# Expert rows scattered onto a copy of the tokens, and a sorting table made by one-hot products

### Which function is being tuned?

```python
h = h + _L0_ffn_ref(_layernorm(h, axis=-1), ...)   # 8 experts, each token takes its top 2
h = h + _L1_attn_ref(_layernorm(h, axis=-1), ...)
h = h + _L1_ffn_ref(_layernorm(h, axis=-1), ...)   # 16 experts, each takes its top 256 tokens
h = h + _L2_attn_ref(_layernorm(h, axis=-1), ...)
h = h + _L2_ffn_ref(_layernorm(h, axis=-1), ...)
h = h + _L3_attn_ref(_layernorm(h, axis=-1), ...)
h = h + _L3_ffn_ref(_layernorm(h, axis=-1), ...)   # 8 experts, each token takes its top 1
return h

# _L0_ffn_ref
topk_vals, topk_idx = jax.lax.top_k(router_logits, TOP_K)
routing_weights = jax.nn.softmax(topk_vals, axis=-1)
h = jax.nn.gelu(jnp.einsum('th,efh->etf', xf, Wi) + bi[:, None, :], approximate=False)
expert_out = jnp.transpose(jnp.einsum('etf,ehf->eth', h, Wo) + bo[:, None, :], (1, 0, 2))
out = jnp.einsum('tk,tkh->th', routing_weights, jnp.take_along_axis(expert_out, topk_idx[:, :, None], axis=1))
```

### Which lines change?

`yd` begins as a copy of `R.h` instead of zeros, so the expert rows are added onto the tokens themselves. `add_rows` is gone: the last thing `expert_blocks` does is to issue the load of `yd` into `R.h` in four pieces, with a semaphore for each; the next stage's statistics wait for their piece. In the last stage the table is copied from DRAM to the output in DRAM instead. In `dispatch` the table in DRAM is replaced by products on TensorE: for each of the N = 16 or 32 groups of 128 entries, a one-hot matrix of the row in its slot (128x128) times a one-hot matrix of the column that holds the token's number and its score (128 x 2C, with C = 48 or 32 columns), all summed in one PSUM bank. Empty slots get their spare row by an addition. `choose` stores `R.h` to `yd` after the shared expert's rows are in it.

```diff
@@ normalise @@
                 def stats(g):
+                    if R.due:
+                        dve.wait_ge(R.back[g], R.due)
                     for t in range(4 * g, 4 * g + 4):
@@ ffn0, ffn1 and ffn3 (there with out=R.out) @@
-        add_rows(nc, R, "f0a", yd)
@@ expert_blocks, SyncE @@
+                sp.wait_ge(s.sum, 1)
+                if out is None:
+                    for g in range(TILES // 4):
+                        sp.dma_start(R.h[:, 4 * g:4 * g + 4], dst[g * BLK:(g + 1) * BLK].rearrange("(t p) d -> p t d", p=P)).then_inc(R.back[g], 16)
+                    R.due += 16
+                else:
+                    sp.dma_start(out.rearrange("(p t) d -> p (t d)", p=P), dst[0:TOK].rearrange("(p t) d -> p (t d)", p=P)).then_inc(s.out, 16)
+                    sp.wait_ge(s.out, 16)
@@ expert_blocks, GpSimd @@
                 pool.wait_ge(sst[(NBLK - 1) % 2], 32 * ((NBLK - 1) // 2 + 1))
+                nc.gpsimd.sem_inc(s.sum, 1)
@@ dispatch, SyncE @@
-                sp.dma_start(tab, I["empty"][0:NBLK * ROWS]).then_inc(s.tab, 16)
                 sp.dma_start(xd[0:TOK].rearrange("(t p) d -> p t d", p=P), R.xn[:]).then_inc(s.x, 16)
+                sp.dma_start(yd[0:TOK].rearrange("(t p) d -> p t d", p=P), R.h[:]).then_inc(s.x, 16)
                 sp.wait_ge(s.z, 1)
-                sp.dma_start(yd[0:TOK].rearrange("(t p) d -> p t d", p=P), zero[:]).then_inc(s.x, 16)
...
-                sp.wait_ge(s.sc, 16 * K * TILES)
-                sp.dma_start(sorted_[:], tab.rearrange("(b p) c -> p b c", p=P)).then_inc(s.ld, 16)
@@ dispatch, GpSimd (zero is now [P, RT, D], an eighth of the old tile; a few small iotas more) @@
-                for k in range(K):
-                    for t in range(TILES):
-                        nc.gpsimd.indirect_dma_start(tab, bass.IndirectOffsetOnAxis(ap=slot[:, k, t:t + 1], axis=0),
-                                                     pair[:, k, t], None).then_inc(s.sc, 16)
@@ dispatch, TensorE @@
+                pe.wait_ge(s.put, 1)
+                for j in range(N):
+                    pe.wait_ge(s.at, j // TILES + 1)
+                    last = nc.tensor.matmul(po[:, 0:2 * C], at[:, j], put[:, j].rearrange("p a c -> p (a c)"),
+                                            start=(j == 0), stop=(j == N - 1))
+                last.then_inc(s.done, 1)
@@ dispatch, VectorE (the block table, past, wf and which, now stands behind this) @@
-                nc.vector.tensor_copy(slot[:], sf[:]).then_inc(s.slot, 1)
-                dve.wait_ge(s.ld, 16)
-                nc.vector.tensor_copy(ids[:], sorted_[:, :, 0])
-                nc.vector.tensor_copy(score[:], sorted_[:, :, 1].bitcast(F32))
+                own.link(nc.vector.tensor_copy(slot[:], flat(sf[:])))
+                for k, op in enumerate((ALU.bitwise_and, ALU.bitwise_and, ALU.logical_shift_right)):
+                    own.mark(nc.vector.tensor_tensor(cut[:, k], slot[:], bits[:, k:k + 1].broadcast_to([P, N]), op))
+                own.settle()
+                own.link(nc.vector.tensor_copy(cutf[:], cut[:]))
+                own.mark(nc.vector.tensor_tensor(val[:], flat(token[:]), cutf[:, 1], ALU.subtract))
+                own.link(nc.vector.tensor_tensor(to[:], every(col[:], N), each(cutf[:, 2], C), ALU.is_equal))
+                nc.vector.tensor_tensor(put[:, :, 0], to[:], each(val[:], C), ALU.mult)
+                for k in range(K):
+                    here = slice(k * TILES, (k + 1) * TILES)
+                    last = nc.vector.tensor_tensor(put[:, here, 1], to[:, here], each(takes[k][1], C), ALU.mult)
+                last.then_inc(s.put, 1)
+                for k in range(K):
+                    here = slice(k * TILES, (k + 1) * TILES)
+                    nc.vector.tensor_tensor(at[:, here], every(lane[:], TILES), each(cutf[:, 0, here], P),
+                                            ALU.is_equal).then_inc(s.at, 1)
...
+                dve.wait_ge(s.done, 1)
+                nc.vector.tensor_tensor(ids[:], po[:, 0:C], flat(empty[:]), ALU.add)
+                nc.vector.tensor_copy(score[:], po[:, C:2 * C])
@@ choose, SyncE @@
-                sp.wait_ge(s.z, 1)
-                sp.dma_start(yd.rearrange("(t p) d -> p t d", p=P), zero[:]).then_inc(s.x, 16)
...
+                sp.wait_ge(s.acc, TILES)
+                sp.dma_start(yd.rearrange("(t p) d -> p t d", p=P), R.h[:]).then_inc(s.x, 16)
                 sp.wait_ge(s.x, 32)
@@ program @@
+        if on("f3"):
+            return
         with phase(nc, "out", "d") as (block, s):
```

More of the change, by code:

```diff
@@ L1276, in expert_blocks @@
 def expert_blocks(nc, R, tag, NBLK, F, up, down, act_fn, glu, src, ids, score, dst, bias=None, which=None,
-                  rounded=False):
+                  rounded=False, out=None):
     FC = F // P
@@ L1313, in expert_blocks @@
         with phase(nc, tag, "w0", "w1", "x0", "x1", "tr", "xt", "up", "gate", "hid", "down", "ev",
-                   "st0", "st1", "stored", "ro") as (block, s):
+                   "st0", "st1", "stored", "ro", "sum", "out") as (block, s):
             sx, sw, sst = (s.x0, s.x1), (s.w0, s.w1), (s.st0, s.st1)
@@ L1464, in dispatch @@
     K = len(takes)
+    N = K * TILES
+    C = NBLK * RT
     I32 = mybir.dt.int32
-    tab = nc.dram_tensor(tag + "_tab", [NBLK * ROWS, 2], U32).ap()
     with Mem(nc, tag) as m:
@@ L1483, in dispatch @@
         sf = m.sb("sf", [P, K, TILES])
[L1484 to L1487, removed]
+        slot = m.sb("slot", [P, N], I32)
+        bits = m.sb("bits", [P, 3], I32)
+        cut = m.sb("cut", [P, 3, N], I32)
+        cutf = m.sb("cutf", [P, 3, N])
+        token = m.sb("token", [P, K, TILES])
+        val = m.sb("val", [P, N])
+        lane = m.sb("lane", [P, P])
+        col = m.sb("col", [P, C])
+        empty = m.sb("empty", [P, NBLK, RT])
+        at = m.sb("at", [P, N, P])
+        to = m.sb("to", [P, N, C])
+        put = m.sb("put", [P, N, 2, C])
+        zero = m.sb("zero", [P, RT, D])
         pp = m.ps("before", [P, 512])
         pn = m.ps("number", [P, 512])
-        with phase(nc, tag, "c", "io", "one", "mask", "mm", "z", "x", "v", "tab", "slot", "sc", "ld") as (block, s):
+        po = m.ps("sorted", [P, 512])
+        with phase(nc, tag, "c", "io", "one", "mask", "mm", "z", "x", "v", "at", "put", "done") as (block, s):
             @block.sync
@@ L1493, in _ @@
                 sp.dma_start(below[:], I["below"]).then_inc(s.c, 16)
-                sp.dma_start(tab, I["empty"][0:NBLK * ROWS]).then_inc(s.tab, 16)
                 sp.dma_start(xd[0:TOK].rearrange("(t p) d -> p t d", p=P), R.xn[:]).then_inc(s.x, 16)
+                sp.dma_start(yd[0:TOK].rearrange("(t p) d -> p t d", p=P), R.h[:]).then_inc(s.x, 16)
                 sp.wait_ge(s.z, 1)
-                sp.dma_start(yd[0:TOK].rearrange("(t p) d -> p t d", p=P), zero[:]).then_inc(s.x, 16)
-                sp.dma_start(xd[TOK:TOK + ROWS].rearrange("(q p) d -> p q d", p=P), zero[:, 0:RT]).then_inc(s.x, 16)
-                sp.dma_start(yd[TOK:TOK + ROWS].rearrange("(q p) d -> p q d", p=P), zero[:, 0:RT]).then_inc(s.x, 16)
-                sp.wait_ge(s.sc, 16 * K * TILES)
-                sp.dma_start(sorted_[:], tab.rearrange("(b p) c -> p b c", p=P)).then_inc(s.ld, 16)
+                sp.dma_start(xd[TOK:TOK + ROWS].rearrange("(q p) d -> p q d", p=P), zero[:]).then_inc(s.x, 16)
+                sp.dma_start(yd[TOK:TOK + ROWS].rearrange("(q p) d -> p q d", p=P), zero[:]).then_inc(s.x, 16)
                 sp.wait_ge(s.x, 64)
@@ L1506, in _, with iota @@
             def _(pool):
[L1507 to L1510, removed]
-                for k in range(K):
[L1512 to L1516, removed]
-                for k in range(K):
-                    for t in range(TILES):
-                        nc.gpsimd.indirect_dma_start(tab, bass.IndirectOffsetOnAxis(ap=slot[:, k, t:t + 1], axis=0),
-                                                     pair[:, k, t], None).then_inc(s.sc, 16)
+                def iota(out, pattern, base=0, step=0):
+                    nc.gpsimd.iota(out, pattern, base=base, channel_multiplier=step,
+                                   allow_small_or_imprecise_dtypes=True).then_inc(s.io, 1)
+                iota(lim[:], [[ROWS, 8]])
+                iota(blk[:], [[1, NBLK]])
+                nc.gpsimd.memset(zero[:], 0.0).then_inc(s.z, 1)
+                iota(lane[:], [[1, P]])
+                iota(col[:], [[1, C]])
+                iota(empty[:], [[0, NBLK], [P, RT]], base=TOK, step=1)
+                for k in range(K):
+                    iota(token[:, k], [[P, TILES]], base=-TOK, step=1)
             @block.tensor
@@ L1542, in flat, with each, every @@
                     return ap.rearrange("p t e -> p (t e)")
+                def each(ap, width):
+                    return ap.unsqueeze(2).broadcast_to([P, ap.shape[1], width])
+                def every(ap, n):
+                    return ap.unsqueeze(1).broadcast_to([P, n, ap.shape[1]])
```

(35 more changed lines are left out.)

### What does the profiler show before the change?

One profiled execution on the slowest core, in us unless ns is written; L12 is line 12 of the kernel. 1 busy time (PEld: TensorE's weight loads), 2 busy tenths in 40 slices (PEclk: granted clock), 3 DMA queues, 4 the chain that ended last, 5 costly groups with the idle time before them and its releaser, 6 DMA issues. The chain is left out here.

```text
span 3558.6 us, 64585 instructions
## 1 busy us (share of the span) xinstructions
PE 2793.8 (79%) x24854; PEld 1952.8 (55%) x24854; DVE 1822.5 (51%) x3479; ACT 1069.3 (30%) x1765; POOL 1185.1 (33%) x979
## 2 busy tenths in 40 slices
PE   5777299688678879958789997778887788766396
PEld 5456289645564569945679994633323233323395
DVE  6364200165732442223657761217988899896122
ACT  2232034200212101122333322125455555543021
POOL 3000445351001113300036650004655566564253
PEclk9867599898776669979999998778889999998598
DMA  5000166410001025510000003001111111110364
GB/s 131 13 2 6 45 156 167 118 25 1 2 9 53 0 76 148 148 46 1 2 3 5 4 8 85 4 13 42 42 41 40 42 45 42 42 44 13 78 157 125
DMA packets 103179, 180.01 MB, mean 51 GB/s; under 512 B 27302, under 2 KB 66906, under 8 KB 99514
## 3 DMA queue, kind: packets, MB, share of 16 engines
q1 hardware_dynamic: 79914, 154.72, 15.6%
q0 software_dynamic: 23040, 22.09, 3.3%
HBM read 153.37 MB, written 23.48 MB: 50 GB/s over the span
## 5 line engine op out<-in xcount | busy, mean ns | idle before, releaser
L2205 POOL TENSOR_TENSOR ms_H<-ms_H,ms_Cs 128x512 f32<-128x512 f32 x384 | 487.7, 1299 | 380.5 <-DVE ms_H L2405 380.5
L2277 PE MATMUL ms_y<-ms_H,ident 128*128 128x512 f32 x768 | 407.1, 644 | 101.6 <-POOL ms_H L2205 91.8
L2342 ACT ACTIVATE ms_dA<-ms_dt,ms_A 128x504 f32<-128x504 f32 x384 | 266.1, 710 | 220.1 <-DVE ms_H L2405 216.5
L2277 PEld LDWEIGHTS ms_y<-ms_H,ident 128*128 128x128 f32 x768 | 135.7, 196 | 353.6 <-POOL ms_H L2205 281.0
L2405 DVE TENSOR_TENSOR_SCAN ms_H<-ms_dA,ms_x 128x512 f32<-128x512 f32 x256 | 296.9, 1200 | 16.0 <-ACT ms_dA L2342 15.8
L1134 POOL TENSOR_TENSOR nw_T<-nw_N,nw_i 128x384 f32<-128x384 f32 x192 | 188.6, 1014 | 101.2 <-DVE nw_N L1248 94.4
L2399 DVE TENSOR_TENSOR ms_x<-ms_w,ms_du 128x512 f32<-128x512 f32 x256 | 163.7, 685 | 49.8 <-PE ms_w L2243 47.9
L1381 PE MATMUL f1e_u<-f1e_xT,f1e_wu 96*128 96x256 f32 x768 | 170.8, 383 | 0.9 <-ACT f1e_xT L1407 0.9
L1381 PEld LDWEIGHTS f1e_u<-f1e_xT,f1e_wu 96*128 96x128 f32 x768 | 147.1, 192 | 21.0 <-issue 1.3
L2405 DVE TENSOR_TENSOR_SCAN ms_H<-ms_dA,ms_w 128x512 f32<-128x512 f32 x128 | 152.5, 1192 | 0.0
L1207 ACT ACTIVATE nw_Q<-nw_p 128x384 f32<-128x384 f32 x192 | 94.4, 492 | 185.5 <-PE nw_p L1153 185.5
(11 more groups left out here) (475 smaller groups left out, 5351.1 us busy)
## 6 DMA issues: line engine op xcount, KB each, us to landing
ms_Cs<-ms_C SPq DMA_DIRECT2D x128, 256.0 KB, 3.2
f1e_wu<-in_f_up SPq DMA_DIRECT2D x16, 1152.0 KB, 7.4
f0e_wu<-in_f_up SPq DMA_DIRECT2D x24, 576.0 KB, 4.0
f0e_wd<-in_f_down SPq DMA_DIRECT2D x24, 576.0 KB, 5.6
f3e_wu<-in_f_up SPq DMA_DIRECT2D x16, 768.0 KB, 5.4
f1e_wd<-in_f_down SPq DMA_DIRECT2D x16, 576.0 KB, 8.4
tok_xt<-in_x SPq DMA_DIRECT2D x16, 480.0 KB, 4.2
f3e_wd<-in_f_down SPq DMA_DIRECT2D x16, 384.0 KB, 5.8
```

The costliest lines, as they stand in the source:

```text
L2205: nc.gpsimd.tensor_tensor(H[:, q % RD], H[:, q % RD], Cs[:, n % RC], ALU.mult).then_inc(s.hc, 1)
L2277: nc.tensor.matmul(py[c][:], R.ident[:], H[:, (n * DC + c) % RD], start=False, stop=(n == NS - 1)).then_inc(s.yy, 1)
L2342: nc.scalar.activation(seqs(dA[:, q % RA])[:, :, 1:], seqs(dts[:, b, c])[:, :, 1:], ACT.Exp, scale=A[:, c, n:n + 1]).then_inc(s.ea, 1)
```

### How fast was the old version?

| what | us |
|---|---|
| median time of three runs | 3559.86 |
| profiled execution: its time, its span | 3560.41, 3558.6 |
| TensorE busy over the span | 2793.8 (79%) |
| first sorting phase: first instruction, first gather of the next phase | 385.0, 442.1 |
| last sorting phase: first instruction, first gather of the next phase | 3317.0, 3354.8 |
| one scatter of the table by GpSimd (32 and 16 of them), idle between two | 0.96, 0.30 |
| cast of the mask in the last sorting phase; memset by GpSimd at the same time | 2.69, 2.65 |
| loads of `yd` issued | 696.8, 1550.3, 3540.3 |
| store of the output issued | 3551.5 |
| TensorE's granted clock, 385 to 452 us and 475 to 550 us | 0.50, 1.00 |
| TensorE's granted clock, 550 to 690 us | 0.99 |

### What was predicted before the run?

The kernel was taken as a serial chain of stages with barriers. Gains of 25 (first sorting), 18 (last sorting), 15 (stage ends) and 9 (kernel's end) sum to 67 us: 3560 - 67 = 3493 us, range 3480 to 3508.

### Faster or slower?

Faster: a run takes 2.3% less time than it did.

The changed kernel takes 3480.03 us (median of four runs, 3476.8 to 3485.78) against 3563.14 us before; the ratio is 0.9769 with a 95% interval of 0.9748 to 0.9790.

What follows compares the result with a forecast made beforehand.

Steps and rivals of the forecast that it cites:

- the changed steps lie in series with the rest: Whole kernel: nearly all that changes lies on the serial path; the expert blocks, about 250 us a stage, keep their work.
- VectorE's part of the sorting: First sorting: 1536 + 3072 columns, and 2048 before TensorE starts, take 7.3 us, plus 1 us of small steps.
- TensorE's part in the first sorting: First sorting: 64 passes with 96 columns take 14 us, estimated from 64 small passes that took 11.9 us.
- The short memset and the moved block table: Last sorting: 3 us more gained, as the memset no longer holds VectorE's mask cast and the block table moves behind.
- the table itself: Last sorting: building the table takes 13 us for 28.6, a gain of 15 us.
- The ends of the first two expert stages: From the load's issue to the next statistics, 11.5 us fall to about 4, gaining 7.5 us twice, 15 in all.
- The kernel's end: After the last expert stage: 18 us from the load's issue become one DRAM copy of about 9 us, gaining 9.
- The store of the tokens to the table: Copying the tokens to the table replaces a store of zeros of the same size and costs nothing.
- the four terms given for the first sorting: First sorting: VectorE 7.3 us, small steps 1, TensorE 14 and evicting 1, given as 24 us for 48.5, gain 25.
- the three stretches of expert blocks: Expert blocks of all stages: taken as roughly 740 us together; 10% slower would cancel the gain.
- The rival that a busier TensorE would cost the expert blocks clock: Expert blocks: 10% slower from lower granted clock, giving 3567 us; strongest way to end slower, chance of slower 0.01.

### Why was the prediction right, and its gain 16 us too small?

The main cause of the 83 us is the sorting table. In the old kernel GpSimd scattered 32 and 16 groups of 128 slots one by one, 1.26 us from start to start, with TensorE, VectorE and ScalarE idle; 48.3 and 28.4 us passed between the slots and the table. The one-hot products need 18.0 and 12.5. With the scatters alone put back into the changed kernel, the time went from 0.9769 to 0.9901 of the old one: 47 us of the 83. The two phases in the traces say 31.0 + 17.8 = 48.8. The other part of the gain, 38.7 us in the traces, lies at the ends of the three expert stages: 26.6 of it stays when the loads and the last copy are issued behind the expert blocks' phase, as in the old kernel (there is still no addition and no separate store), and 12.1 comes from their earlier issue.

The direction was right for the reason given, work taken off a serial path, and one step of the sum failed, at the ends of the stages. That the time fell inside its range of 3480 to 3508 us was luck: the median is 3480.03, and two of four executions lie below 3480.

Point by point:

- That the changed steps lie in series with the rest: right. The first stage's expert blocks took 245.3 us before and 245.6 after from first gather to last scatter, so what left the sorting left the total.
- VectorE's part of the sorting, reckoned from columns at 3.36 us per 3072: right. 8.3 us were forecast to the first product and 8.6 passed.
- TensorE's part in the first sorting, 14 us for 64 passes, scaled up by columns from router products of 8 columns at a mean clock of 0.59: too large. It took 9.2 us. The granted clock was 0.50 for the first 4 us and 1.00 from 406.1 us on. In the last sorting the clock stayed at 0.50, and 32 passes took 7.1 us where 7 were forecast. The columns did not set the time: at 0.50 a pass took 0.21 to 0.22 us with 8 columns (the router products after the change, 64 in 13.8 us), with 64 (the last sorting) and with 96 (the first 4 us of the first sorting), and at 1.00 about 0.11 us. So 14 us is what 64 passes take at 0.50 throughout, and the missed term is the rise of the clock. It came later in the traces of the three experiments that keep these products, which took 10.2 to 10.3 us. That is 5 of the 16 us in the profiled execution. The Trainium skill ("TensorE: Matmul & The Clock Gate", What's actually happening) says that the clock depends on how busy TensorE has been recently, 1.2 GHz at the idle level and 2.4 at the other; the first sorting agrees, with 0.50 and then 1.00. The last sorting shows no such rise: TensorE was busy through its 7.1 us of products, and the clock stayed at 0.50.
- The short memset and the moved block table, 3 us in the last sorting: right in kind. The mask's cast fell from 2.69 to 0.23 us once GpSimd's memset beside it was 0.42 us instead of 2.65. But from the phase's start to the slots it took 5.8 us instead of 7.7, a gain of 1.9 and not 3, because the counting products then wait for a load and start 1.9 us into the phase instead of 3.2, while the table itself gained 15.9 us where 15 were forecast, so the whole phase gained 17.8 us where 18 were forecast. The Trainium skill ("SBUF — State Buffer", SBUF: two separate sides) describes a port pair that GpSimd shares with some of VectorE's operations and that one of the two holds for a whole instruction; these durations fit it.
- The ends of the first two expert stages, 7.5 us each for a wait from the load's issue to the statistics that falls from 11.5 to 4 us: too small, and the step that failed. It took the moment of the load's issue as given. The load used to be issued 9.4 us after the last scatter, and only 3.7 of that was the scatter's landing; the other 5.7 was the end of the phase. Issued inside the phase, the load runs under that end, and the statistics start 9.4 us after the last scatter instead of 20.9. The wait from the issue is 5.7 us and not 4, because the phase's end outlasts the first pieces, but the issue is 5.7 us sooner. The gain was 11.5 and 10.6 us, 7 more than forecast.
- The kernel's end, a gain of 9 us for one copy in DRAM in place of load, addition and store: too small for the same reason. The copy lands in 6.9 us, so from the issue to the end 7.8 us pass where 9 were forecast, and it is issued 6.2 us sooner after the last scatter. The gain was 16.6 us.
- The store of the tokens to the table, put at nothing against the store of zeros: right by the trace. In both sorting phases it lands 10.8 us after its issue, 14.5 and 8.3 us before the first gather; in the second expert stage it lands 50 us before. No run tested it alone.
- The sums: the four terms given for the first sorting make 23.3 us, not 24, and the three stretches of expert blocks take 675 us together, not some 740. Neither changes the forecast by more than 1 us.

The place of the loads was tested by itself. With the same loads and the same copy issued from a short phase behind the expert blocks, and still no addition, the kernel took 3492.56 us; the three stretches grew by 12.1 us. In that kernel, where the load stands as the forecast had it, the statistics start 3.6 us after its issue in the first stage, and the ends gain 8.0, 7.7 and 11.0 us where 7.5, 7.5 and 9 were forecast. So the forecast left out the 12.1. With GpSimd made to run 5.5 us of memsets after its last wait, and the loads issued as early as ever, the statistics moved by 5.5 and 5.2 us and the kernel took 3498.0 us. So it is GpSimd that ends the phase, with 5.7 to 5.9 us of something that the trace shows as no instruction. With one load in place of four, the statistics waited for the load and started 2.0 and 0.9 us later; with four they wait for the phase's barrier.

The missed terms are 6 (the first sorting, 5 of them TensorE), 7 (two ends) and 7.6 (the kernel's end), 20.5 us in all. The rest of the kernel gave 4 us back: the first sorting began 2.1 us later after router products at a clock of 0.50 instead of 0.59, and the last expert stage took 2.1 us longer from first gather to last scatter. The experiments' traces differ among themselves by as much in parts that no edit touches (the first gather comes at 413.3 us in the changed kernel, and at 418.4, 417.5 and 415.0 us in three others with the same sorting), so nothing is read from these 4 us. The rival that a busier TensorE would cost the expert blocks clock fell: from 26 us after the first gather on, their granted clock is 1.00 in both traces. Over the first 26 us its mean rose from 0.70 to 0.74 in the first stage and fell from 0.72 to 0.65 in the last, so it moved both ways.

What stays open: what GpSimd does in the 5.7 us. Two phases in which it issues no indirect DMA don't have them, as the last section shows; but no run took the indirect DMAs out of an expert phase.

### What carries over to other kernels?

When a phase is followed by a transfer, ask what lies between the last data and the transfer's issue, not only how long the transfer takes: here 5.7 us of a phase's end could be hidden by issuing the load inside the phase, and were worth 12 us of the 83 at three places. Many small indirect DMAs in a row cost their issue, 1.26 us each here, and a table of a few thousand entries was built on TensorE and VectorE in 0.37 and 0.44 of the time. An accumulator in DRAM that starts as a copy of the running sum costs no more here than one that starts as zeros, since its store lands before the first gather, and it saves the addition.

### What did the runs show of the hardware?

GpSimd ended a phase with indirect DMAs 5.7 us after its last wait, and, with 5.5 us of memsets put behind that wait, 5.9 us after the last memset: the time is not counted from the last DMA, and other work of GpSimd doesn't hide in it. Two phases in which GpSimd issues no indirect DMA were spared it. In the first phase of the kernel after, GpSimd alone works, and the next phase starts 0.7 us after its last instruction ends:

```profile
1.19 0.28 POOL L119 TENSOR_SCALAR_AFFINE_SELECT ident<-ident 128x128 f32<-128x128 f32 x1
2.18 0.49 SPq L156 DMA_DIRECT2D tok_lns<-in_tok_ln  x1
```

In the same trace the phase of the scan ends 4.0 us after GpSimd's last multiplication there (3174.5 to 3178.4 us), and 0.9 us after VectorE's last instruction, so it doesn't hold 5.7 us of GpSimd's either.

TensorE's clock rose in the middle of one run of products and not in another of nearly the same kind. The windows of the kernel after, cut to those instructions (us, PE busy and instructions, PEld, DVE, granted clock, DMA share, GB/s):

```profile
404.10:405.10 1.00, 1.00 (x7) 1.00 (x6) 0.00 (x0) 0.50 0.00 0
405.10:406.10 1.00, 1.00 (x7) 1.00 (x7) 0.00 (x0) 0.55 0.00 0
406.10:407.10 1.00, 1.00 (x11) 1.00 (x11) 0.00 (x0) 1.00 0.00 0
...
3281.78:3283.80 2.02, 2.02 (x10) 1.88 (x9) 0.00 (x0) 0.50 0.00 0
```

The counts include passes that cross a window's edge. The first run of products had 64 passes of 96 columns and reached 1.00 after 4 us; the second had 32 of 64 columns and ended after 7 us at 0.50. In three more traces the second ended at 0.50 too, and the first was still at 0.50 after 5.0, 5.6 and 5.7 us.
